# The end of a mixture-of-experts kernel: order of GpSimd's indirect DMAs, its last wait, and how the last tile's answer is formed

## The chip, the cores and the metric

The kernel runs on one core of a Trainium2 chip. The metric is the time of one execution on the device in microseconds (us), the median of a few runs. Engines are named as in the profile: PE is TensorE's matmul, PEld its weight load, DVE is VectorE, ACT is ScalarE, POOL is GpSimd, SP is SyncE; a name with a q behind it (POOLq) is that engine's sequencer.

## The reference, cut to what matters

Four residual blocks follow one another on `x` of 16 x 128 rows of 256 numbers: cross attention over a context, a slot memory, a second cross attention with 16 heads and a small feed-forward, and a mixture of experts. Only the last block matters here:

```python
scores = softmax(x @ gate_w.T)
topk_ids, topk_w = grouped_topk(scores)            # 2 of 8 experts a row, weights normed
gu = einsum('th,eih->tei', x, w13_weight)          # 512 gate and 512 up columns an expert
act = silu(gu[..., :512]) * gu[..., 512:]
out = einsum('tei,ehi->th', act * combine[:, :, None], w2_weight)
x = x + out
```

Each of the 2,048 rows gets the answers of its two experts, weighted, added to it.

## The kernel before

The expert block is worked in 39 tiles (`NT`) of 128 rows; a tile holds rows of one expert. Everything is float32. The rows of `x` are stored to `out_d`, their normed form to `xh_d` (and `early_d` for the first half), and then for tile t:

- GpSimd's `fetch(t)` (line 399) is an indirect DMA that gathers the tile's 128 normed rows, with their expert weights, into `XI[t % 4]`. It waits until PE has turned tile t - 4 (`xt_ps`) and DVE has picked that tile's weights (`picked_ok`), since both read the buffer that it fills.
- SP loads the expert's first weights, 1 MB, into `W13[t % 4]` (line 354). The second weights of all experts lie in SBUF already.
- PE's `turn_in(t)` transposes the rows (line 896, copied out by ACT line 657), `gate_up(t)` makes 32 matmuls (line 892), ACT's `gate(t)` (line 661) and DVE's `gated(t)` (line 2009) form the activations, PE's `down(t)` makes four products with the second weights (line 1188). The profile records each of these float32 products as two matmuls.
- DVE's `pick(t)` (lines 2002 and 2004) forms the weight of each row, `row_w`, out of the gathered rows.
- ACT's `answer(t)` (line 668) scales the product by `row_w` into `YO[t % 4]` and signals `y_ok`.
- GpSimd's `add(t)` (line 412) is an indirect DMA that adds the 128 rows of `YO` to their places in `out_d` in device memory. It first waits for `y_ok` and for the landing of the addition before it (semaphore `added`, 16 a landing), so that two additions to one row can't overlap.

In PE's loop a step t is `turn_in(t + 2)`, `gate_up(t + 1)`, `down(t)`. GpSimd's order in the loop is `add(t)`, then `fetch(t + 6)`, as long as there is a tile to fetch.

The last two tiles are handled apart, so that addition 38 need not wait for the landing of addition 37. `match_rows` compares their row numbers; where both hold one row, addition 37 leaves it out (`row_last`), and tile 37's answer for it is brought to tile 38 by a product with the 0/1 matrix `same`. So the end is: `down(37)`, `down(38)`, then `same_sums` (one product, line 1205, recorded at line 892) into a bank of its own; ACT's `answer(38)`; DVE's `add_matched` (line 1997), which adds the two; and `add(38)`, which waits for that (`pair_added`) and for the landing of addition 36 only.

SP waits at its end for the landing of all additions (line 355). Then the block ends: each engine runs a DRAIN, and all meet at a barrier (both shown at line 70).

Of the kernel before, what the change touches and what calls it, by code (L numbers as in the profile page):

```python
# [7 lines left out]
ALU = mybir.AluOpType  # L8
# [3 lines left out]
P = 128  # L12
B, S, D = 16, 128, 256
# [10 lines left out]
NE, INTER = 8, 512  # L24
NGRP, NPICK = 4, 2
ROW = D + NE
NT = B * S * NPICK // P + NE - 1
# [4 lines left out]
DEEP, AHEAD = 4, 6  # L32
# [36 lines left out]
def build(nc, x_d, ctx_d, ctxT_d, keep_d, fold_d, rows_d, w13_d, w2_d, xh_d, early_d, out_d):  # L69
    with ExitStack() as stack:  # L70
        def sb(name, shape, dt=F32):
            return stack.enter_context(nc.sbuf_tensor(name, shape, dt))

        def sem(name):
            return stack.enter_context(nc.semaphore(name))
# [4 lines left out]
        W13_N, W2_N = KD * 2 * INTER, INTER // P * D  # L80
        arena = sb("arena", [P, NG * LANE + 2 * 1024])
        w2e = arena[:, 0:NE * W2_N]
# [75 lines left out]
        by_query = sb("by_query", [P, 2 * D])  # L158
# [7 lines left out]
        for g in range(NG):  # L166
# [2 lines left out]
        norms = ("xh", "ch", "xh2", "xh3", "xh4")  # L169
        minus_half = sb("minus_half", [P, GB])  # L170
        mark = sb("mark", [P, 1])
        same, spread_rows = by_query[:, 0:P], by_query[:, P:2 * P]
        pair_rows, pair_hit, row_last = sb("pair_rows", [P, 2]), sb("pair_hit", [P, 2]), sb("row_last", [P, 1], mybir.dt.int32)
        warm = sb("warm", [P, GB])
        nm = [sb(f"nm{g}", [P, GB]) for g in range(NG)]
# [42 lines left out]
        e_id = sb("e_id", [P, NT], mybir.dt.int32)  # L218
# [3 lines left out]
        row_w = [sb(f"row_w{u}", [P, 1]) for u in range(DEEP)]  # L222
        row_w8 = [sb(f"row_w8{u}", [P, NE]) for u in range(DEEP)]
        at = KEEP["wih"][0]
# [5 lines left out]
        HA = [keep[:, at + INTER * n:at + INTER * n + INTER] for n in range(2)]  # L230
        YO = [spare_yo[:, D * n:D * n + D] for n in range(DEEP)]
# [20 lines left out]
        pair_ok, pair_ps, pair_known, pair_sum, pair_added = (sem(t) for t in ("pair_ok", "pair_ps", "pair_known", "pair_sum", "pair_added"))  # L252
# [5 lines left out]
        xt_ps, xt, g_ps, u_ps, silu, act_ok, y_ps, y_ok, picked_ok, added = (  # L258
            sem("e_" + t) for t in ("xt_ps", "xt", "g_ps", "u_ps", "silu", "act_ok", "y_ps", "y_ok", "picked_ok", "added"))
# [8 lines left out]
        XT_PS, Y_PS = ps[:, 4, 0:D], [ps[:, 5 + u, 0:D] for u in range(2)]  # L268
# [12 lines left out]
        def bank(k):  # L281
            return ps[:, k, :]

        ATTEND, FEED = 6, 7
# [74 lines left out]
        def _(pool):  # L359
# [24 lines left out]
            def fetch(t):  # L384
                if not t:
                    pool.wait_ge(blank_out, 48)
                    for g in range(EB // GB):
                        pool.wait_ge(stored[g], 48)
                    pool.wait_ge(weights_in, 32)
                    pool.wait_ge(routed, 1)  # L390
                if t == EARLY:
                    for g in range(EB // GB, NG):
                        pool.wait_ge(stored[g], 32)
                    pool.wait_ge(weights_in, 48)
                    pool.wait_ge(routed, 2)
                if t >= DEEP:
                    pool.wait_ge(xt_ps, t - DEEP + 1)
                    pool.wait_ge(picked_ok, t - DEEP + 1)
                pool.indirect_dma_start(out=XI[t % DEEP], out_offset=None, in_=early_d if t < EARLY else xh_d,
                                        in_offset=bass.IndirectOffsetOnAxis(ap=row_no[:, t:t + 1], axis=0)).then_inc(xi_in[t % DEEP], 16)  # L400


            def add(t):
                pool.wait_ge(y_ok, t + 1)
                if t == NT - 2:
                    pool.wait_ge(pair_known, 1)
                if t == NT - 1:
                    pool.wait_ge(pair_added, 1)
                if t:
                    pool.wait_ge(added, 16 * min(t, NT - 2))  # L410
                rows_at = row_last[:, 0:1] if t == NT - 2 else row_no[:, t:t + 1]
                pool.indirect_dma_start(out=out_d, out_offset=bass.IndirectOffsetOnAxis(ap=rows_at, axis=0),  # L412
                                        in_=YO[t % DEEP], in_offset=None, compute_op=ALU.add).then_inc(added, 16)
# [72 lines left out]
            fetch(5)  # L486
            fetch(6)
            add(0)
            add(1)
            add(2)  # L490
            fetch(7)
            fetch(8)
# [10 lines left out]
            fetch(14)  # L503
            add(8)
            for t in range(EARLY, NT):
                add(t)
                if t + AHEAD < NT:
                    fetch(t + AHEAD)


        @block.scalar
        def _(act):
# [150 lines left out]
            def answer(m, r):  # L663
                act.wait_ge(y_ps, DEEP * m + r + 1)
                act.wait_ge(picked_ok, DEEP * m + r + 1)
                if r >= DEEP:
                    act.wait_ge(added, 16 * (DEEP * m + r - DEEP + 1))
                act.activation(YO[r % DEEP], Y_PS[r % 2], ACT.Copy, scale=row_w[r % DEEP][:, 0:1]).then_inc(y_ok, 1)
# [213 lines left out]
            answer(0, NT - 3)  # L882
            gate(0, NT - 1)
            answer(0, NT - 2)
            answer(0, NT - 1)


        @block.tensor
        def _(pe):
            def mm(out, pairs):  # L890
                for k, (w, m) in enumerate(pairs):
                    ins = pe.matmul(out, w, m, start=(k == 0), stop=(k == len(pairs) - 1))  # L892
                return ins
# [283 lines left out]
            def down(m, r):  # L1177
                t = DEEP * m + r
                at = pe.value_load(e_id[0:1, bass.ds(t, 1)], min_val=0, max_val=NE - 1) * W2_N
                pe.wait_ge(act_ok, t + 1)  # L1180
                if not r:
                    pe.wait_ge(w2_in, 16 * NE)
                if r == 1:
                    pe.wait_ge(s["oq"], B)
                if r >= 2:
                    pe.wait_ge(y_ok, t - 1)
                for k in range(INTER // P):
                    ins = pe.matmul(Y_PS[r % 2], HA[r % 2][:, k * P:(k + 1) * P], w2e[:, bass.ds(at + k * D, D)],  # L1188
                                    start=(k == 0), stop=(k == INTER // P - 1))
                ins.then_inc(y_ps, 1)  # L1190
# [7 lines left out]
                pe.wait_ge(pair_ok, 1)  # L1198
                turn(bank(FEED)[:, 0:P], spread_rows).then_inc(pair_ps, 1)

            def same_sums():

                pe.wait_ge(pair_known, 1)
                pe.wait_ge(y_ok, NT - 1)
                mm(bank(FEED)[:, 0:D], [(same, YO[(NT - 2) % DEEP])]).then_inc(pair_sum, 1)

            def idle(n):

# [339 lines left out]
            tiles_of(pe, step)  # L1548
            gate_up(0, NT - 1)
            down(0, NT - 2)  # L1550
            down(0, NT - 1)
            same_sums()


        @block.vector
        def _(dve):
            settle = dve.drain
# [433 lines left out]

            def add_matched():

                dve.wait_ge(y_ok, NT)
                dve.wait_ge(pair_sum, 1)
                last = YO[(NT - 1) % DEEP]
                dve.tensor_tensor(last, last, bank(FEED)[:, 0:D], ALU.add).then_inc(pair_added, 1)

            def pick(m, r):
                t, u = DEEP * m + r, r % DEEP  # L2000
# [311 lines left out]
            tiles_of(dve, step)  # L2312
            gated(0, NT - 1)
            add_matched()


# [86 lines left out]
```

## Time and profile before

| | us |
|---|---|
| median of 3 runs | 556.96 (556.67 to 556.97) |
| the profiled execution, its own time | 557.58 |
| its span, first to last instruction | 555.8 |
| PE busy in the span | 538.8 (97%) |
| VectorE, ScalarE, GpSimd busy | 283.3, 253.9, 168.6 |

The span is the time from the first to the last instruction that the profiler recorded; the execution's own time is 1.8 us more. The mean granted clock of TensorE is 0.995 of full speed. Busy time does not count what a sequencer does by itself, such as waits, a DRAIN or the barrier.

### The profile page before, as it was taken

The page shows a single profiled execution, that of the slowest core. Times are in us where ns is not written, and L with a number is a line of the kernel's source. Part 1 is how long each engine was busy: PE and PEld are TensorE (multiplying, and loading weights), DVE is VectorE, ACT ScalarE, POOL GpSimd, SP SyncE. Part 2 cuts the span into 40 slices and gives each one's busy share as a digit, 9 for nine tenths or more (in the row PEclk, how much of TensorE's full clock was granted, in tenths as well). Part 3 has the DMA queues.
Part 4 walks back from the last instruction along what each step waited for, and adds up shares of the span by engine and source line. Part 5 has one row for each costly group of instructions (what it writes and reads, how often), then busy time and mean ns, then how long its engine had stood idle before and what let it go on. Part 6 is the DMA issues. An engine that isn't in the chain of part 4 may idle for free.

```text
span 555.8 us, 11058 instructions
## 1 busy us (share of the span) xinstructions
PE 538.8 (97%) x3967; PEld 444.4 (80%) x3968; DVE 283.3 (51%) x847; ACT 253.9 (46%) x587; POOL 168.6 (30%) x152
## 2 busy tenths in 40 slices
PE   9999999999999999999999999999999999999993
PEld 7887868777555677767776789999999999999992
DVE  4867676988452776855778775632111211121210
ACT  1344476363346766688688825622222221212220
POOL 2211000002154222342222052344435353545332
PEclk9999999999999999999999999999999999999997
DMA  8930000000010000120370567978778787777722
GB/s 326 398 134 1 2 0 2 0 2 1 38 39 0 2 2 1 42 74 1 115 303 6 208 231 257 267 208 269 235 223 258 226 255 222 256 219 258 211 28 28
DMA packets 28651, 74.30 MB, mean 134 GB/s; under 512 B 5600, under 2 KB 20320, under 8 KB 23360
## 3 DMA queue, kind: packets, MB, share of 16 engines
q1 hardware_dynamic: 14368, 57.68, 29.3%
q0 software_dynamic: 7488, 10.39, 9.5%
q10 hardware_dynamic: 6752, 5.67, 3.1%
q8 instruction: 25, 0.41, 0.3%
q14 instruction: 18, 0.15, 0.1%
HBM read 62.88 MB, written 10.85 MB: 133 GB/s over the span
## 4 chain that ended last, share of the span: by engine, by line
PE 94%; DVE 2%; ACT 2%; issue 0%; POOLq 0%; DVEq 0%; ACTq 0%; POOL 0%
PE ps L892 65%; PE ps L1188 12%; PE ps L896 10%; PE ps L1036 1%; PE ps L1045 1%; ACT ring L607 1%; PE ps L1048 1%; PE ps L1039 1%; PE ps L976 1%; PE ps L1019 1%; ACT ring L614 1%; DVE heads_out L1723 0%; POOLq L70 0%; DVE by_query L1719 0%; DVE OT L1726 0%
## 5 line engine op out<-in xcount | busy, mean ns | idle before, releaser
L892 PE MATMUL ps<-keep,arena 128*128 128x128 f32 (+2 forms) x976 | 114.9, 274 | 0.0
L892 PEld LDWEIGHTS ps<-keep,arena 128*128 128x128 f32 x976 | 112.8, 192 | 1.5 <-issue 1.1
L2009 DVE TENSOR_TENSOR keep<-keep,ps 128x512 f32<-128x512 f32 x39 | 26.8, 688 | 147.4 <-PE ps L892 134.9
L412 POOL DMA_INDIRECT out_x<-arena,row_no x38 | 59.9, 1577 | 102.5 <-DVE row_w L2004 52.0
L1188 PE MATMUL ps<-arena,keep 128*128 x312 | 73.7, 380 | 0.1
L657 ACT COPY keep<-ps 128x256 f32<-128x256 f32 x39 | 14.5, 372 | 107.4 <-PE ps L896 104.1
L371 POOL TENSOR_TENSOR ring<-arena,keep 128x512 f32<-128x512 f32 x32 | 33.4, 1049 | 98.3 <-PE ps L892 81.1
L1188 PEld LDWEIGHTS ps<-arena,keep 128*128 128x128 f32 x312 | 56.4, 190 | 6.6 <-issue 0.5
L607 ACT ACTIVATE ring<-ps,mx 128x128 f32<-128x128 f32 x192 | 52.1, 403 | 7.4 <-DVE mx L1709 6.3
L892 PE MATMUL ps<-ring,arena 128*32 128x128 f32 (+1 forms) x640 | 53.3, 349 | 1.4 <-ACT ring L614 1.3
L363 POOL TENSOR_TENSOR var_x<-var_x,minus_half 128x4 f32<-128x4 f32 x16 | 16.5, 1036 | 115.7 <-DVE var_x L1565 115.7
L892 PE MATMUL ps<-arena,keep 128*128 128x256 f32 (+1 forms) x144 | 44.2, 454 | 0.5 <-ACT arena L561 0.5
L614 ACT COPY ring<-ps 128x1024 f32<-128x1024 f32 x32 | 33.2, 1037 | 15.1 <-PE ps L896 14.5
L661 ACT ACTIVATE keep<-ps 128x512 f32<-128x512 f32 x39 | 23.3, 596 | 35.7 <-PE ps L892 35.6
L1709 DVE TENSOR_REDUCE mx<-ps 128x8 f32<-128x1024 f32 x24 | 29.2, 1216 | 19.2 <-PE ps L892 19.0
L892 PE MATMUL ps<-keep,w_first 128*128 128x128 f32 x320 | 37.7, 275 | 0.0
L896 PEld LDWEIGHTS ps<-keep,ring 128*128 128x128 f32 x256 | 28.3, 141 | 11.8 <-issue 8.2
L892 PEld LDWEIGHTS ps<-keep,w_first 128*128 128x128 f32 x320 | 36.7, 192 | 0.1
L892 PEld LDWEIGHTS ps<-ring,arena 128*32 128x32 f32 (+1 forms) x640 | 22.5, 124 | 17.6 <-issue 14.3
L892 PEld LDWEIGHTS ps<-arena,keep 128*128 128x128 f32 x144 | 26.4, 190 | 12.4 <-issue 9.5
L896 PE MATMUL ps<-keep,ring 128*128 128x128 f32 x256 | 34.2, 277 | 1.5 <-ACT ring L614 1.2
L892 PEld LDWEIGHTS ps<-OT,keep 128*128 128x128 f32 x256 | 29.8, 192 | 6.3 <-issue 3.8
(266 smaller groups left out, 816.4 us busy)
## 6 DMA issues: line engine op xcount, KB each, us to landing
arena<-in_w SPq DMA_DIRECT2D x29, 1024.0 KB, 5.1
w_first<-in_w SPq DMA_DIRECT2D x10, 1024.0 KB
arena<-in_w SPq DMA_DIRECT2D x8, 512.0 KB, 7.3
keep<-in_keep SPq DMA_DIRECT2D x1, 3115.0 KB, 21.0
ring<-in_fold SPq DMA_DIRECT2D x1, 2112.0 KB, 12.6
arena<-in_x SPq DMA_DIRECT2D x4, 512.0 KB, 10.5
arena<-in_ctxT SPq DMA_DIRECT2D x4, 512.0 KB, 7.1
out_x<-arena ACTq DMA_DIRECT2D x4, 512.0 KB, 3.1
```

Of the source, the lines that this page charges most:

```text
L363: pool.tensor_tensor(v[:, :], v[:, :], minus_half[:, :], ALU.pow).then_inc(s["rs_" + name], 1)
L371: pool.tensor_tensor(KB[u % 2], KT[g][:, t, bb * S:(bb + 1) * S].unsqueeze(1).broadcast_to([P, HT4, S]), kept("head_mask").unsqueeze(2).br ...
L412: pool.indirect_dma_start(out=out_d, out_offset=bass.IndirectOffsetOnAxis(ap=rows_at, axis=0), in_=YO[t % DEEP], in_offset=None, compute_o ...
L607: ins = act.activation(PP[u % 2][:, h, :], scores_of(u)[:, h, :], ACT.Exp, bias=mx[u % 2][:, h:h + 1], scale=1.0)
L614: act.copy(PQ[u % 2], ps[:, 4:6, :].rearrange("p t (h n) -> p (t h) n", h=4)).then_inc(s["pt"], 1)
L657: act.copy(XIT[r % 2], XT_PS.rearrange("p (k n) -> p k n", k=KD)).then_inc(xt, 1)
L661: act.activation(HA[r % 2], ps[:, 2 * (r % 2), :], ACT.Silu).then_inc(silu, 1)
L892: ins = pe.matmul(out, w, m, start=(k == 0), stop=(k == len(pairs) - 1))
L896: return pe.transpose(out, t, ident)
L1188: ins = pe.matmul(Y_PS[r % 2], HA[r % 2][:, k * P:(k + 1) * P], w2e[:, bass.ds(at + k * D, D)], start=(k == 0), stop=(k == INTER // P - 1))
L1709: dve.tensor_reduce(mx[u % 2][:, :], scores_of(u), AXX, ALU.max, negate=True).then_inc(s["neg"], 1)
L2009: dve.tensor_tensor(HA[r % 2], HA[r % 2], ps[:, 2 * (r % 2) + 1, :], ALU.mult).then_inc(act_ok, 1)
```

## The change

Three places change. In GpSimd's loop the gather `fetch(t + 6)` stands ahead of `add(t)` instead of behind it. Behind the loop GpSimd gets a wait for the landing of all 39 additions, as SP has one. And the last tile's answer is formed otherwise: the product with `same` goes between the third and the fourth product of the last `down`, ACT's `answer(38)` is left out, and DVE copies the product with `same` to SBUF (`matched`, a part of a buffer that is free by then) and then forms `Y * row_w + matched` in one instruction straight from PSUM. `add(38)` no longer waits for `y_ok`, only for `pair_added` and addition 36.

```diff
         def add(t):
-            pool.wait_ge(y_ok, t + 1)
+            if t < NT - 1:
+                pool.wait_ge(y_ok, t + 1)
...
             for t in range(EARLY, NT):
-                add(t)
                 if t + AHEAD < NT:
                     fetch(t + AHEAD)
+                add(t)
+            pool.wait_ge(added, 16 * NT)
...
             answer(0, NT - 2)
-            answer(0, NT - 1)
...
-            def same_sums():
-                pe.wait_ge(pair_known, 1)
-                pe.wait_ge(y_ok, NT - 1)
-                mm(bank(FEED)[:, 0:D], [(same, YO[(NT - 2) % DEEP])]).then_inc(pair_sum, 1)
+            def last_down():
+                at = pe.value_load(e_id[0:1, NT - 1:NT], min_val=0, max_val=NE - 1) * W2_N
+                pe.wait_ge(act_ok, NT)
+                pe.wait_ge(y_ok, NT - 2)
+                for k in range(INTER // P):
+                    if k == INTER // P - 1:
+                        pe.wait_ge(pair_known, 1)
+                        pe.wait_ge(y_ok, NT - 1)
+                        mm(bank(FEED)[:, 0:D], [(same, YO[(NT - 2) % DEEP])]).then_inc(pair_sum, 1)
+                    ins = pe.matmul(Y_PS[(NT - 1) % 2], HA[(NT - 1) % 2][:, k * P:(k + 1) * P], w2e[:, bass.ds(at + k * D, D)],
+                                    start=(k == 0), stop=(k == INTER // P - 1))
+                ins.then_inc(y_ps, 1)
...
             down(0, NT - 2)
-            down(0, NT - 1)
-            same_sums()
+            last_down()
...
             def add_matched():
-                dve.wait_ge(y_ok, NT)
                 dve.wait_ge(pair_sum, 1)
-                last = YO[(NT - 1) % DEEP]
-                dve.tensor_tensor(last, last, bank(FEED)[:, 0:D], ALU.add).then_inc(pair_added, 1)
+                dve.tensor_copy(matched, bank(FEED)[:, 0:D])
+                settle()
+                dve.wait_ge(y_ps, NT)
+                dve.wait_ge(added, 16 * (NT - DEEP))
+                dve.scalar_tensor_tensor(YO[(NT - 1) % DEEP], Y_PS[(NT - 1) % 2], row_w[(NT - 1) % DEEP][:, 0:1], matched,
+                                         ALU.mult, ALU.add).then_inc(pair_added, 1)
```

## Rows read from the trace of the kernel before

**Rows 1.** Page: busy time by engine, the chain by engine, one group's idle time

```profile
PE 538.8 (97%) x3967; PEld 444.4 (80%) x3968; DVE 283.3 (51%) x847; ACT 253.9 (46%) x587; POOL 168.6 (30%) x152
...
PE 94%; DVE 2%; ACT 2%; issue 0%; POOLq 0%; DVEq 0%; ACTq 0%; POOL 0%
...
L1188 PE MATMUL ps<-arena,keep 128*128 x312 | 73.7, 380 | 0.1
```

**Rows 2.** Chain that ended last, its final pieces (start us, length us, what)

```profile
542.17 3.47 PE ps L1188 x16
...
546.17 0.43 DVE arena L1997
...
546.63 0.61 POOL out_x L412
547.24 1.86 POOLq L70
```

**Rows 3.** Timeline of the end (start us, length us, instruction, idle before it, releaser)

```profile
532.06 0.16 DVE L2002 TENSOR_TENSOR row_w<-tile_hot,keep 128x8 f32<-128x8 f32 x1
532.21 1.56 POOL L412 DMA_INDIRECT out_x<-arena,row_no  x1 [3.01 <-DMA out_x<-arena,row_no]
...
536.86 1.55 POOL L412 DMA_INDIRECT out_x<-arena,row_no  x1 [3.09 <-DMA out_x<-arena,row_no]
...
541.33 1.56 POOL L412 DMA_INDIRECT out_x<-arena,row_no  x1 [2.92 <-DMA out_x<-arena,row_no]
...
543.94 0.47 ACT L668 ACTIVATE arena<-ps,row_w 128x256 f32<-128x256 f32 x1 [2.92 <-PE ps L1188]
...
545.47 0.59 PE L892 MATMUL ps<-arena,by_query 128*128 128x256 f32 x2
...
545.69 1.55 POOL L412 DMA_INDIRECT out_x<-arena,row_last  x1 [2.80 <-DMA out_x<-arena,row_no]
...
547.55 1.56 POOL L412 DMA_INDIRECT out_x<-arena,row_no  x1 [0.30 <-issue]
```

**Rows 4.** Waits of SP's queue, 540 to 556 us (total us, times, longest)

```profile
SPq L70 <- DMA out_x<-arena,row_no: 29.9, 1, 29.9
SPq L70 <- PEq L70: 4.3, 1, 4.3
```

**Rows 5.** Line 70, the block's end (ns min/median/max, first and last start us)

```profile
L70 POOLq EVENT_SEMAPHORE  x2: 17/17/17, 555.6 to 555.7; - x2
...
L70 POOLq DRAIN  x1: 8425/8425/8425, 547.1 to 547.1; - x1
L70 SPq COMPARE_BRANCH  x1: 41/41/41, 551.3 to 551.3; - x1
```

**Rows 6.** Timeline of POOL alone, 510 to 529.6 us

```profile
522.02 1.57 POOL L412 DMA_INDIRECT out_x<-arena,row_no  x1 [2.72 <-DVE row_w L2004]
523.90 1.02 POOL L399 DMA_INDIRECT keep<-normed,row_no  x1 [0.30 <-issue]
527.62 1.57 POOL L412 DMA_INDIRECT out_x<-arena,row_no  x1 [2.71 <-DMA out_x<-arena,row_no]
```

**Rows 7.** Line 354, SP's loads of expert weights, 480 to 540 us

```profile
L354 SPq DMA_DIRECT2D arena<-in_w x6: 332/333/333, 482.4 to 521.1; - x6
...
DMA to landing us min/median/max: 4.8/4.9/5.1
```

**Rows 8.** DVE groups by shape (us busy, mean ns, idle before)

```profile
L1615 DVE SCALAR_TENSOR_TENSOR arena<-ps,sm,arena 128x256 f32<-128x256 f32 x16 | 7.0, 476 | 4.1 <-PE ps L892 4.0
...
L1733 DVE TENSOR_TENSOR arena<-arena,ps 128x256 f32<-128x256 f32 x16 | 6.6, 410 | 7.0 <-PE ps L892 7.0
```

**Rows 9.** Line 2391, the program's start: DRAINs

```profile
L2391 DVEq DRAIN  x1: 10/10/10, 0.1 to 0.1; - x1
...
L2391 POOLq DRAIN  x1: 171/171/171, 0.3 to 0.3; - x1
```

**Rows 10.** Page, POOL's root of four numbers a partition

```profile
L363 POOL TENSOR_TENSOR var_x<-var_x,minus_half 128x4 f32<-128x4 f32 x16 | 16.5, 1036 | 115.7 <-DVE var_x L1565 115.7
```

More of the change, by code:

```diff
@@ L171, in build @@
         mark = sb("mark", [P, 1])
-        same, spread_rows = by_query[:, 0:P], by_query[:, P:2 * P]
+        same, spread_rows, matched = by_query[:, 0:P], by_query[:, P:2 * P], by_query[:, 2 * P:2 * P + D]
         pair_rows, pair_hit, row_last = sb("pair_rows", [P, 2]), sb("pair_hit", [P, 2]), sb("row_last", [P, 1], mybir.dt.int32)
```

## Prediction

> **What bounds the kernel now.** I read the page first: PE is busy 97% of the span, is 94% of the chain that ended last, and its groups have next to no idle time before them [rows 1]. So up to its last matmul the time is PE's, and nothing that the change does on another engine shortens it. What is left is the time behind PE. The chain's last pieces give it: the last 16 down matmuls end at 542.17 + 3.47 = 545.64, ScalarE and VectorE have the last answer ready at 546.17 + 0.43 = 546.60, and then come two pieces of GpSimd to 549.10 [rows 2]. The chain stops there, 6.7 us short of the span's end at 555.8, so the timeline and the sequencers' rows have to tell the rest. In the timeline the reader is to see that additions 34 to 37 start at 532.21, 536.86, 541.33 and 545.69, each released by the landing of the one before, and that addition 38 starts at 547.55, directly behind the 1.55 us that GpSimd spends on 37 [rows 3]. SP's waits say when the last one lands: SP leaves its wait at 551.3, and then waits once more for 4.3 us, at the barrier [rows 4, 5]. That view names PE's sequencer, but PE's last matmul ended at 546.06 [rows 3]; the one that came late is GpSimd, whose DRAIN began at 547.1 and took 8.425 us, to 555.55 [rows 5]. It is 0.25 us more from there to the span's end.
>
> So behind PE's end lie four stretches: the last answer (to 546.60), GpSimd's queue (to 547.55), addition 38 on its way (to 551.3), and 4.25 us of which only GpSimd's DRAIN is the owner. The change touches all four.
>
> **Gathers ahead of additions.** Before, the order is add 31, gather 37, add 32, gather 38, add 33; after, it is gather 37, add 31, gather 38, add 32, add 33. Gathers and additions still take turns; each gather takes the place of the one before it, one turn of 5.6 us earlier [rows 6]. Does anyone wait for a gather? Gather 38 is issued at 523.90 and the first that reads it is VectorE at 532.06, 8.2 us later [rows 3, 6]: no. Does an addition come later, because a gather now stands in front of it? The gather takes 1.02 us of GpSimd directly behind an addition, and GpSimd then idles 2.71 us until that addition has landed [rows 6]; the gather stays within this gap. The order costs nothing as long as that landing is later than the gather's issue. If that cover were gone, it would cost 1.02 + 0.30 = 1.3 us once.
>
> One small thing is gained: addition 32 no longer has a gather behind it in the DMA queue. From 32 to 33 it takes 527.62 - 522.02 = 5.60 us, from 33 to 34 without a gather 532.21 - 527.62 = 4.59 [rows 3, 6]. But the first also has a 1 MB weight load in the way, issued at 521.1 and 4.9 us on its way to about 526.0 [rows 7], which stays. The bounds are 0 (all is the load's) and 1.0 us (all is the gather's). Since the load alone covers 4.0 of the 5.6 us, I take 0.1. Additions 33 to 37 hang on landings [rows 3], so that this passes through to 37, and to 38.
>
> **The last answer.** PE makes the same 18 matmuls behind each other and ends at 546.06 as before; two of them change places [rows 3]. The product with `same` needs tile 37's answer, ready at 543.94 + 0.47 = 544.41 [rows 3]; with 3.47 / 16 = 0.217 us a matmul the three products ahead of it last until 542.17 + 14 x 0.217 = 545.2 [rows 2], so PE doesn't stall. ScalarE's 0.47 us and VectorE's 0.43 us in a row give way to a copy and one VectorE instruction. The copy starts when the product with `same` is out, about 545.7. Its price isn't in the trace at this shape; I take 0.41 to 0.48 from the two rows of 128x256 out of PSUM [rows 8], so it ends by 546.2, about when PE does. The last instruction has ScalarE's form of work, a scale and an add out of PSUM, 0.476 us [rows 8]: from about 546.2 to 546.7, or 546.8 with the pipeline's settling. That is 0.1 to 0.2 us later than 546.60, not earlier. It is hidden: GpSimd can't start addition 38 before it is through with 37, at 545.69 + 1.55 + 0.30 = 547.55 [rows 3]. The cover is some 0.8 us. I count nothing; without the cover it costs 0.2.
>
> **GpSimd's wait at its end.** It adds one wait that is over at 551.3, when SP's is [rows 5]. Nothing is queued behind it on GpSimd but the DRAIN, which moves from 547.1 to 551.3. The question is only how long the DRAIN then takes. The trace has two DRAINs of GpSimd: 8.425 us with two additions on their way [rows 5], and 0.171 us at the start, with none [rows 9]. From below I bound it by the second; from above by the first, whole (551.3 + 8.4). What I can work out of the first: GpSimd's own work ended at 547.55 + 1.56 = 549.11 [rows 3], the last landing was 551.3, the DRAIN's end 555.55. So 6.44 us are behind its own work and 4.25 us behind the landing. I take the value of the row that is nearest in state, with nothing in flight: 0.17 us. Then the barrier opens at 551.3 + 0.17, and the span ends 0.25 us later, at 551.7: 4.1 us less.
>
> Here a page of the Trainium skill bears on it. "VectorE: DVE Perf Modes", section "The DRAIN you can't avoid", says that the DRAINs of a program's frame are some 12 ns each on all five engines; the 10 ns of VectorE's at the start agree, GpSimd's 171 ns and 8,425 ns don't [rows 5, 9]. By 12 ns the estimate would be another 0.16 us lower.
>
> **The sum.** Order of gathers -0.1, last answer 0, DRAIN -4.1: -4.2 in the span. The profiled execution took 557.58 for a span of 555.8; it lies 0.62 above the median of 556.96, so I take the difference from the median: 552.8 us.
>
> **Rivals.**
>
> *The DRAIN ends a fixed time behind the last landing.* If GpSimd learns late of a landing, or has 4.25 us of closing work for it, then the end stays 551.3 + 4.25 + 0.25, and the wait in front of it changes nothing: 556.9 with the 0.1. For it speaks that the DRAIN was 2.2 us into its time, with GpSimd's engine idle, when the landing came, and still took 4.25 us [rows 3, 5]; a DRAIN that only watches for landings would have ended at once. Against it, nothing but the short row at the start [rows 9].
>
> *The DRAIN is work of its own length, and the change starts it later.* It has 6.44 us of work from the time that GpSimd is free, whatever the DMAs do; they land within it. Put behind the landing it ends at 551.3 + 6.44 = 557.74 and the span at 558.0: 2.2 us slower, 559.2. It decides from the point where the work that is left at 551.3 is over 4.25 us. For it speaks that GpSimd has issued 78 DMAs here (a gather and an addition for each of 39 tiles) against none at the start, so the two rows differ in more than what is in flight; against it, that nothing in the trace shows such work.
>
> Beside it: the Trainium skill, "Perfetto Trace Analysis", section "Sequencer-only Instruction (DRAIN, etc)", says that the profile shows such an instruction from when its waits are met, so that the 8.425 us would be execution. By that alone all of it would move: 551.3 + 8.425 + 0.25 = 560.0, 4.2 us slower, 561.1. The row at hand overlaps 1.56 us of GpSimd's other work [rows 3, 5], so I take 6.44.
>
> *Only the additions' chain moves.* Addition 37 starts 1.28 us behind its answer (545.69 against 544.41), a backlog that gathers may have a part in. If the new order ends it, 38 starts at the earliest behind its answer, 546.8 and a little, for 547.55: 0.6 us. With a DRAIN that follows the landing this gives 556.4.
>
> **How the numbers follow.** The short DRAIN 0.45, the fixed time behind the landing 0.29, work of its own length 0.24, the chain alone 0.02. About 0.2%, 1.1 us, is what a measurement of this kernel can tell from no change. The first case is faster, the second and fourth the same, the third slower: 0.45, 0.31, 0.24. The likeliest gives 552.8, with a range of its own from 552.2 (the additions' 0.6 us on top) to 553.8 (a DRAIN that costs one short operation of GpSimd's software, 1.04 us [rows 10], instead of 0.17). Both signs hold much, so the range reaches from 552.2 to the third case's 559.2; what it leaves out is a DRAIN that moves whole.
>
> **What would show it.** In the changed profile GpSimd's DRAIN should start at about 551.2 and take 0.2 us, and SP's second wait should fall from 4.3 us to under 0.5. If the DRAIN starts there and takes 4.2 or 6.4 us, the second or third case holds. PE should end within 0.1 us of 546.06 with no new gap in its last 18 matmuls, VectorE's copy lie ahead of 546.3 and its last instruction end near 546.7, and addition 38 start at 547.4 to 547.6, still behind 37. A gap of PE at `turn_in`, or additions further apart than 5.6 us, would mean that the gathers' order costs something. What makes the prediction wrong is first of all the DRAIN.

## The result, and the profile after

The changed kernel takes 558.93 us (median of 8 runs, 558.38 to 559.41), the kernel before 556.96 beside it (8 runs, 556.41 to 557.24): a ratio of 1.0036 with an interval of 1.0025 to 1.0047. It is 2.0 us slower; 4.2 us faster was forecast. Ratios here and below are worked out from the executions, not from the two medians. Further down, two executions of e10 (562.5 us) that ran in a slower state are left out of its ratio but stand in its median.

The profiled execution of after has a span of 557.0 us. It runs 1.0 us ahead of that of before from a place that the change doesn't touch: addition 0, which stands ahead of the changed loop in both, starts at 336.54 against 337.55, and PE's last matmul ends at 545.03 against 546.06. In the traces of the experiments addition 0 starts anywhere from 336.3 to 338.5. So I compare times from PE's end. First the end of the timeline of after (start us, length us, instruction, idle before it, releaser):

```profile
540.99 1.89 PE L1189 MATMUL ps<-arena,keep 128*128 x8
...
542.72 1.46 PE L1212 MATMUL ps<-arena,keep 128*128 x6
...
544.01 0.59 PE L893 MATMUL ps<-arena,by_query 128*128 128x256 f32 x2
...
544.44 0.59 PE L1212 MATMUL ps<-arena,keep 128*128 x2
544.59 1.56 POOL L413 DMA_INDIRECT out_x<-arena,row_last  x1 [2.90 <-DMA out_x<-arena,row_no]
544.64 0.42 DVE L2003 COPY by_query<-ps 128x256 f32<-128x256 f32 x1 [2.70 <-PE ps L893]
545.22 0.48 DVE L2007 SCALAR_TENSOR_TENSOR arena<-ps,row_w,by_query 128x256 f32<-128x256 f32 x1 [0.15 <-PE ps L1212]
546.45 1.56 POOL L413 DMA_INDIRECT out_x<-arena,row_no  x1 [0.30 <-issue]
```

PE's last 18 matmuls follow one another without a gap. The copy takes 0.42 us, the last instruction 0.48 and ends at 545.70, 0.67 behind PE's end (before 0.54). Addition 38 starts 1.42 us behind PE's end (before 1.49), still 0.30 behind 37. All this is the same within 0.15 us [rows 3]. The gathers stand ahead of the additions as the change has them. Here additions 31 and 32 with gather 38 between them, where before gather 38 came behind addition 32 [rows 6]:

```profile
515.57 1.59 POOL L413 DMA_INDIRECT out_x<-arena,row_no  x1 [2.75 <-DVE row_w L2015]
517.46 0.99 POOL L399 DMA_INDIRECT keep<-normed,row_no  x1 [0.30 <-issue]
521.11 1.59 POOL L413 DMA_INDIRECT out_x<-arena,row_no  x1 [2.66 <-DMA out_x<-arena,row_no]
```

The difference comes behind PE's end, in the block's end (line 70: ns min/median/max, first and last start us):

```profile
L70 POOLq EVENT_SEMAPHORE  x2: 17/17/17, 556.9 to 556.9; - x2
...
L70 SPq COMPARE_BRANCH  x1: 41/41/41, 550.2 to 550.2; - x1
L70 POOLq COMPARE_BRANCH  x1: 41/41/41, 550.2 to 550.2; - x1
L70 POOLq DRAIN  x1: 6430/6430/6430, 550.4 to 550.4; - x1
```

GpSimd's wait ends with SP's at 550.2, the last landing. Its DRAIN then starts, at 550.4, and takes 6.43 us with nothing in flight, to 556.8. Before, it took 8.425 us, of which 1.99 lay beside GpSimd's own last instruction: 6.44 behind that [rows 3, 5]. So it looks like the same work, which now begins behind the landing instead of 2.2 us ahead of it. SP's waits, 540 to 558 us, tell the same: its second wait, at the barrier, is 6.6 us for 4.3 [rows 4].

```profile
SPq L70 <- DMA out_x<-arena,row_no: 29.8, 1, 29.8
SPq L70 <- PEq L70: 6.6, 1, 6.6
```

### The profile page after: what moved, and what is told of

Read it like the earlier page. It is cut to its first block, busy times and chain, and to the rows that moved or that the text cites. A ratio compares the mean times of both kernels' runs of the same rounds, so it can differ in the third digit from the quotient of the medians.

```text
span 557.0 us, 11059 instructions
## 1 busy us (share of the span) xinstructions
PE 537.7 (97%) x3967; PEld 443.7 (80%) x3968; DVE 283.9 (51%) x848; ACT 253.4 (45%) x586; POOL 168.4 (30%) x152
## 4 chain that ended last, share of the span: by engine, by line
PE 61%; DMA 27%; issue 6%; ACT 2%; DVE 2%; POOL 1%; ACTq 0%; DVEq 0%; POOLq 0%
PE ps L893 44%; DMA out_x<-arena,row_no 27%; PE ps L897 9%; PE ps L1189 2%; PE ps L1037 1%; PE ps L1046 1%; ACT ring L609 1%; PE ps L1049 1%; PE ps L1040 1%; PE ps L977 1%; PE ps L1020 1%; POOL out_x L413 1%; ACT ring L616 1%; DVE heads_out L1731 0%; PE ps L1118 0%
## 5 line engine op out<-in xcount | busy, mean ns | idle before, releaser
L1189 PE MATMUL ps<-arena,keep 128*128 x304 | 71.9, 380 | 0.1
L1189 PEld LDWEIGHTS ps<-arena,keep 128*128 128x128 f32 x304 | 54.9, 190 | 6.4 <-issue 0.3
L893 PEld LDWEIGHTS ps<-arena,keep 128*128 128x128 f32 x144 | 26.4, 190 | 12.4 <-issue 9.5
```

## The experiments

What was open: is the wait the whole loss, and what is a DRAIN's length made of? Each kernel is compared with the kernel before on the same chip, whose median there was 556.77 us for e1 to e4, 556.58 for e5 to e8, 556.92 for e9 and e10, 556.84 for e11 and e12. From e6 on the executions of a kernel spread over 6 us and more, so that its median says little; the text below says how they lie.

| run | median us (lowest to highest, runs) | ratio to before (95% interval) |
|---|---|---|
| e1_no_end_wait | 556.95 (555.98 to 557.66, 11) | 0.9997 (0.9986 to 1.0007) |
| e2_wait_only | 559.21 (558.64 to 559.76, 6) | 1.0040 (1.0025 to 1.0054) |
| e3_drain_once | 553.85 (553.29 to 554.82, 4) | 0.9938 (0.9919 to 0.9957) |
| e4_drain_each | 580.00 (578.06 to 583.83, 6) | 1.0408 (1.0381 to 1.0435) |
| e5_more_dmas | 559.25 (558.55 to 559.85, 5) | 1.0045 (1.0032 to 1.0058) |
| e6_before_four_drains | 553.62 (552.43 to 559.94, 12) | 0.9967 (0.9936 to 0.9997) |
| e7_after_four_drains | 554.18 (552.92 to 559.80, 12) | 0.9985 (0.9956 to 1.0013) |
| e8_no_wait_four_drains | 553.25 (551.80 to 559.68, 12) | 0.9967 (0.9938 to 0.9996) |
| e9_before_drain_28 | 557.51 (552.93 to 560.09, 12) | 0.9986 (0.9958 to 1.0015) |
| e10_no_wait_drain_28 | 557.71 (552.76 to 562.48, 12) | 0.9979 (0.9949 to 1.0009) |
| e11_drain_once_wait | 556.27 (554.51 to 562.31, 12) | 0.9996 (0.9972 to 1.0020) |
| e12_no_wait_drain_once | 553.64 (552.95 to 559.01, 12) | 0.9962 (0.9939 to 0.9985) |

### Which part costs: the change without its wait, and the wait alone

```diff
             for t in range(EARLY, NT):
                 if t + AHEAD < NT:
                     fetch(t + AHEAD)
                 add(t)
-            pool.wait_ge(added, 16 * NT)
```

> The changed kernel without GpSimd's wait at its end; gathers ahead, product within the last down products and VectorE's last answer stay. Theory 1 (the wait is the whole loss, because it puts a DRAIN of 6.43 us behind the landing instead of beside it): 556.9 us, within 0.3 of the kernel before, the DRAIN over 8 us long again and ending 6.4 us after GpSimd's last DMA instruction. Rival (the gathers' order or the new last answer cost something too): 557.5 us or more.

```diff
                 if t + AHEAD < NT:
                     fetch(t + AHEAD)
+            pool.wait_ge(added, 16 * NT)
```

> The kernel before with GpSimd's wait at its end alone. Theory 1: the whole loss, 558.9 to 559.2 us, the DRAIN 6.4 us long and starting at about 551.3. Rival (the wait costs only together with the other parts): under 558.5 us.

Without the wait the change makes no difference that can be measured (0.9997); the wait alone costs all of it (1.0040). Line 70 of the one without the wait, and then of the kernel before with the wait alone:

```profile
L70 POOLq DRAIN  x1: 8868/8868/8868, 546.2 to 546.2; - x1
```

```profile
L70 POOLq COMPARE_BRANCH  x1: 41/41/41, 550.0 to 550.0; - x1
L70 POOLq DRAIN  x1: 6430/6430/6430, 550.2 to 550.2; - x1
```

In the first GpSimd's last instruction ends at 547.10 + 1.56 = 548.66 and the DRAIN at 555.1: 6.4 us behind it, as before. In the second it is 6.430 us long to the nanosecond, as in the changed kernel. So the order of the gathers and the new last answer are together worth nothing that can be measured, and the loss is the wait's.

### What a DRAIN's length is made of: one in the middle, one behind each addition

```diff
                 add(t)
+                if t == 20:
+                    pool.drain()
                 if t + AHEAD < NT:
                     fetch(t + AHEAD)
```

> The kernel before with one more DRAIN on GpSimd, behind addition 20, when it has issued 47 of its 78 indirect DMAs. Theory A (the DRAIN goes once through each DMA that GpSimd has issued since its last DRAIN, 6.43 us / 78 = 0.082 us each): 3.9 us for the DRAIN in the middle, 2.6 us for the one at the end (31 DMAs), which then ends at about 551.7, so 553.1 us. Theory B (a DRAIN behind any indirect DMA has a fixed 6.4 us): both 6.4 us, 557 us or more. Theory C (the length follows what is in flight): the one in the middle ends with the landing of addition 20, the one at the end is as before, 557 us.

```diff
                 add(t)
+                if t < NT - 3:
+                    pool.drain()
                 if t + AHEAD < NT:
                     fetch(t + AHEAD)
```

> The kernel before with a DRAIN on GpSimd behind each addition from 9 to 35. Theory A: the first takes 25 x 0.082 = 2.1 us, the others about 0.2 us (two DMAs each), the one at the end 0.25 us (three DMAs); the program then ends with SP's wait for the last landing, 4.1 us earlier: 552.9 us. Theory B: 27 x 6.4 us on GpSimd, whose turn becomes some 9.6 us for PE's 5.5: 650 us or more. Theory C: each ends with the landing of the addition in front of it, the one at the end is as before: 557 us.

With one DRAIN in the middle the kernel is 3 us faster than before (four executions). The DRAIN in the middle (line 508) and line 70 of this run:

```profile
L508 POOLq DRAIN  x1: 6704/6704/6704, 456.0 to 456.0; - x1
...
L70 POOLq DRAIN  x1: 5281/5281/5281, 547.5 to 547.5; - x1
L70 SPq COMPARE_BRANCH  x1: 41/41/41, 551.5 to 551.5; - x1
```

The DRAIN at the end has 31 DMAs left and ends at 552.8, 3.5 us behind GpSimd's last instruction (549.26) for 6.44. A fixed length, theory B, is out. Theory A is right in its direction but not in its numbers: 2.6 us were expected, and the DRAIN in the middle took 6.70 us instead of 3.9.

A DRAIN behind each addition makes the kernel 23 us slower. No theory had foreseen that (552.9, 650 and 557 us). Line 508, the DRAINs in the loop, the one at the end, and then the waits of 340 to 580 us (total us, times, longest):

```profile
L508 POOLq DRAIN  x27: 4028/4985/10144, 393.8 to 566.5; - x27
...
L70 POOLq DRAIN  x1: 5432/5432/5432, 576.3 to 576.3; - x1
```

```profile
POOL keep L399 <- DMA out_x<-arena,row_no: 68.7, 17, 8.4
...
PE ps L898 <- DMA keep<-normed,row_no: 18.7, 5, 4.6
```

Each DRAIN begins beside the addition in front of it and is over only when that has landed: the gather behind it waits for the addition's landing (68.7 us), and in the end PE waits for gathers (18.7 us). Theory C has this half right: a DRAIN does wait for what is in flight. But the one at the end isn't "as before": with three DMAs on its list it ends at 576.34 + 5.43 = 581.77, 0.16 us behind the last landing. The landings that the trace has say how long behind a landing the others end: 1.07 us with 25 DMAs on the list, 0.12 with two, 0.07 to 0.08 with one.

So neither theory alone. What fits all DRAINs so far is a picture of two rounds through the list of DMAs that GpSimd has issued since its last DRAIN, 0.041 us a DMA in each, where the second begins only when the last has landed. With 78 DMAs a round is 3.2 us: before, the first ended at 549.11 + 3.2 = 552.3, behind the landing at 551.3, and the second at 555.5 [rows 3, 5]. With 31 the first round (1.3 us) is over ahead of the landing, and the DRAIN ends a round behind it: 551.5 + 1.3 = 552.8. The one in the middle fits too: addition 20 landed at 460.75 and the DRAIN ended at 462.72, 1.97 us later, and a round through 47 is 1.93. No row shows the rounds themselves; what the rows show is the times. The next runs were to test this.

### More DMAs on the list

```diff
             spread_keys(31)
+            for n in range(16):
+                pool.dma_start(spare_d[n:n + 1, :], blank[0:1, 0:D]).then_inc(spare_out, 16)
             fetch(0)
```

> The kernel before with 16 more DMAs of GpSimd, each of one row of 1 KB into a place that nothing reads, while GpSimd is idle ahead of its first gather. The theory after the first four runs (a DRAIN goes twice through the list of the DMAs issued since the last DRAIN, 0.041 us each time for each, and begins its second round only when the last has landed): 94 DMAs, 2 x 94 x 0.041 = 7.7 us from GpSimd's last DMA instruction to the DRAIN's end, against 6.4; 558.2 us. Rival (it counts rows, 16 more of 9,984): 6.4 us and no change, 556.9 us.

Line 70:

```profile
L70 POOLq DRAIN  x1: 9410/9410/9410, 547.6 to 547.6; - x1
```

GpSimd's last instruction ended at 548.32 + 1.57 = 549.89, the DRAIN at 557.0: 7.1 us for 6.44. So 16 rows more among 9,984 make it 0.66 us longer, 0.041 us a DMA: it doesn't go by rows alone. But each of these counts half as much as an indirect one, which the expectation (7.7) had not foreseen. They differ from the others in two respects, plain and of one row instead of 128, and the run can't tell which of the two halves the price. The run is also slower than its DRAIN explains, 2.7 us by the medians for 0.66. Of the 1.4 us between the two profiled executions, PE's later end has 0.45 and the later start of addition 38 behind it 0.3; why they are late stays open.

### A shorter list at the end, with and without the wait

Four more DRAINs, behind the gather, so that it flies beside the addition:

```diff
                 add(t)
                 if t + AHEAD < NT:
                     fetch(t + AHEAD)
+                if t in (14, 20, 26, 31):
+                    pool.drain()
```

> The kernel before with four more DRAINs on GpSimd, behind the gather that follows additions 14, 20, 26 and 31. The theory: they go through 36, 12, 12 and 10 DMAs and end 1.5, 0.5, 0.5 and 0.45 us behind the landing that they wait for; the one at the end has 8 left and ends 0.37 us behind the last landing; 553.0 us. Rival (each holds up the next addition, and the additions are late at the end): additions 37 and 38 over 1 us later than before, 554 us or more.

The same in the changed kernel, where the gather stands ahead of the addition; first with its wait, then without:

```diff
                 if t + AHEAD < NT:
                     fetch(t + AHEAD)
+                if t in (15, 21, 27, 32):
+                    pool.drain()
                 add(t)
             pool.wait_ge(added, 16 * NT)
```

> The changed kernel, GpSimd's wait at its end kept, with four more DRAINs on GpSimd, ahead of additions 15, 21, 27 and 32. The theory: the wait costs one round through the 7 DMAs that are left, 0.3 us, and the time of its own instructions, 0.2 us: 553.4 us. Rival (the wait has a cost of its own that isn't the list's): 554.5 us or more.

> The same without GpSimd's wait at its end. The theory: the DRAIN ends 0.33 us behind the last landing, 552.9 us, 0.4 us under the one with the wait. Rival: as far above as there, or no difference between the two.

Line 70 of the kernel before with four DRAINs, of the changed one with the wait, and of the changed one without it:

```profile
L70 POOLq DRAIN  x1: 4257/4257/4257, 548.1 to 548.1; - x1
L70 SPq COMPARE_BRANCH  x1: 41/41/41, 552.0 to 552.0; - x1
```

```profile
L70 POOLq COMPARE_BRANCH  x1: 41/41/41, 550.4 to 550.4; - x1
L70 POOLq DRAIN  x1: 616/616/616, 550.6 to 550.6; - x1
```

```profile
L70 POOLq DRAIN  x1: 4337/4337/4337, 545.6 to 545.6; - x1
L70 SPq COMPARE_BRANCH  x1: 41/41/41, 549.6 to 549.6; - x1
```

For the DRAIN at the end the theory holds in each. With 8 DMAs left the DRAIN ends at 552.4, 0.4 us behind SP's wait; with 7 at 549.9, 0.3 behind it; and with 7 behind the wait it takes 0.616 us, two rounds of 7 x 0.041. The DRAINs in the loop of these three runs agree. By the landings in the traces they end 1.52 to 1.56 us behind the gather in front of them with 36 or 37 DMAs on the list, 0.53 with 12 and 0.45 with 10; 1.5, 0.5 and 0.45 were expected. So with a short list the wait costs 0.2 us for its own step and a round of 0.3; the medians, 554.18 with it and 553.25 without, can't be told apart by their intervals.

But the rival is true as well, in some executions. Of the 12 of e6, nine lie from 552.4 to 554.5 and three from 559.1 to 559.9; seven of e7 go up to 554.2 and five lie from 558.5 to 559.8; eight of e8 go up to 554.4, and four lie from 557.0 to 559.7. The three profiled executions are all of the lower groups. What happens in the others the next pair shows.

### One DRAIN late in the loop

```diff
                 add(t)
                 if t + AHEAD < NT:
                     fetch(t + AHEAD)
+                if t == 28:
+                    pool.drain()
```

> The kernel before with one more DRAIN on GpSimd, behind the gather that follows addition 28. The theory: it goes through 64 DMAs and ends 2.7 us behind the landing that it waits for; addition 29 is 3 us late, which is made up by addition 33, since an addition behind a weight load lands behind it anyway; the DRAIN at the end has 14 DMAs left and ends 0.61 us behind the last landing: 553.2 us. Rival (an addition that is late misses its turn between two weight loads, and all later ones are a turn of 5.5 us late): 558 to 559 us in some executions, as with four DRAINs.

In the changed kernel without the wait, at the same place:

```diff
                 if t + AHEAD < NT:
                     fetch(t + AHEAD)
+                if t == 29:
+                    pool.drain()
                 add(t)
-            pool.wait_ge(added, 16 * NT)
```

> The changed kernel without GpSimd's wait at its end and with one more DRAIN, ahead of addition 29. The theory: 65 DMAs in it and 13 left at the end, 0.57 us behind the last landing: 553.1 us, the same as the kernel before with one DRAIN in this place. Rival: 558 to 559 us in some executions.

Executions fall in two groups, in the first kernel four from 552.9 to 554.3 and eight from 557.3 to 560.1, in the second three up to 553.6, seven from 557.3 to 558.3 and two at 562.5. So most came out as the rival said, and not at the theory's 553.2 and 553.1. The profiled ones, 558.12 and 558.15, are of the upper groups. Timeline of POOL in the first, additions 28 to 30:

```profile
498.90 1.57 POOL L412 DMA_INDIRECT out_x<-arena,row_no  x1 [2.12 <-DVE row_w L2006]
...
507.87 1.57 POOL L412 DMA_INDIRECT out_x<-arena,row_no  x1 [6.08 <-issue]
...
516.12 1.57 POOL L412 DMA_INDIRECT out_x<-arena,row_no  x1 [5.36 <-DMA out_x<-arena,row_no]
```

Addition 29 starts 9.0 us behind 28 instead of 5.6; 30, which waits for its landing, comes another 8.25 us later. SP issues a 1 MB weight load at 509.1 (line 354 of this run), while 29 is on its way. The DMA queues show what comes of that (packets, MB, share of 16 engines); q1 is SP's load in packets of 8 KB, q0 GpSimd's, a packet of 1 KB for each row of an addition. First 499 to 502 us, when addition 28 is issued, then 511 to 514 us:

```profile
q1 hardware_dynamic: 113, 0.93, 100.1%
```

```profile
q1 hardware_dynamic: 110, 0.90, 78.1%
q0 software_dynamic: 104, 0.11, 22.5%
```

The 128 rows of addition 28 move behind the load in front of it, in 1.2 us (502.3 to 503.5). Those of 29 begin at 510.0, together with the next load, and take turns with its packets one for one: they need 4.7 us, to 514.7. By then the load behind it is issued (514.63), and 30 gets its turn only after that one, from 518.8. So the late addition has lost a turn. Additions 30 to 32 start 9.7 to 10.6 us behind their answers, as they do in the profiled executions of e10 and e11 (9.9 to 10.1); in the kernel before it is 4.4 to 4.5, in the profiled ones of the lower groups (e3, e6, e7, e8) 4.2 to 5.6. In this execution additions 37 and 38 start at 549.80 and 551.65, 4.1 us later than before [rows 3], and the program's end moves with them. What decides whether an execution loses the turn stays open.

The DRAINs do what the theory says also here. The one in the loop ends 2.8 us behind the landing of its gather (64 DMAs; 2.7 were expected), the one at the end 0.6 us behind the last landing (14 DMAs: 550.1 + 5.97 = 556.1, SP's wait at 555.5), in the second kernel 0.57 (13 DMAs).

### The price of the wait with a list of 31, and the best version

The kernel with one DRAIN behind addition 20, now with the wait at its end:

```diff
                 if t + AHEAD < NT:
                     fetch(t + AHEAD)
+            pool.wait_ge(added, 16 * NT)
```

> The kernel before with one more DRAIN behind addition 20, as in the run that gained by it, and with GpSimd's wait at its end. The theory: the wait moves the first round of the last DRAIN, 31 x 0.041 = 1.3 us, from beside the last addition's flight to behind its landing, and adds 0.15 us of its own; so it costs 1.4 us here, not 2.2, and the DRAIN takes 2.6 us: 555.2 us against 553.8 without it. Rival (the wait costs 2.2 us whatever the list holds): 556.0 us.

The changed kernel without its wait, with that one DRAIN:

```diff
                 add(t)
-            pool.wait_ge(added, 16 * NT)
+                if t == 20:
+                    pool.drain()
```

> The changed kernel without GpSimd's wait at its end and with one DRAIN behind addition 20. The theory: 30 DMAs are left at the end, 1.27 us behind the last landing; the gathers' order and the last answer make no difference that can be measured: 553.6 us. Rival (an addition misses its turn between two weight loads): 557 us or more in some executions.

Line 70 of the first and of the second:

```profile
L70 POOLq COMPARE_BRANCH  x1: 41/41/41, 555.1 to 555.1; - x1
L70 POOLq DRAIN  x1: 2581/2581/2581, 555.2 to 555.2; - x1
```

```profile
L70 POOLq DRAIN  x1: 6583/6583/6583, 547.2 to 547.2; - x1
L70 SPq COMPARE_BRANCH  x1: 41/41/41, 552.5 to 552.5; - x1
```

With 31 DMAs and nothing in flight the DRAIN takes 2.58 us: 31 x 0.0832. Together with 6.430 us for 78 and 0.616 for 7 this is a line, 0.043 us + 0.0819 us a DMA. Since their last DRAIN GpSimd has issued nothing but DMAs in the runs with 31 and 7; in those with 78 its other instructions of the whole program (74 in the kernel before) come on top. All three fit one line, so only the DMAs count. The DRAIN of this run ends 2.8 us behind the landing for 1.3 without the wait, so that the wait costs 1.5 us here, close to the theory's 1.4. With the full list the same reckoning gives 2.3 us (6.6 behind the last landing for 4.3), of which the clock shows 2.0 to 2.4. By the clock alone this pair doesn't decide: the 12 executions reach from 554.5 to 562.3, the profiled one (559.86) with late additions as in the pair before, and the lower five, 554.5 to 555.1, lie about 1 us above the 553.85 without the wait.

Both kernels with one DRAIN behind addition 20 and no wait beat the two that were compared: 0.9938 (0.9919 to 0.9957) from the kernel before, 0.9962 (0.9939 to 0.9985) from the changed one, whose 12 executions fall in two groups too, seven up to 553.9 and five from 555.8 to 559.0. The first has only four executions, none of an upper group; with the DRAIN in the same place e11 has seven of 12 from 555.98 up, so more executions may well make its gain smaller.

## Why the prediction was wrong

- *What bounds the kernel; the four stretches behind PE's end*: right. PE's last matmuls take as long as before; PE's end moved only by the 1.0 us that came from ahead of the changed loop. The loss lies in the fourth stretch, GpSimd's DRAIN.
- *Gathers ahead of additions, -0.1*: right within what can be seen. The gathers are issued one turn earlier, 0.30 us behind the addition in front. From addition 32 to 33 it takes 526.48 - 521.11 = 5.37 us, 0.2 less than before. The changed kernel without its wait is at 0.9997, so that the 0.1 drowns in the spread.
- *The last answer, 0*: right. It is ready 0.13 us later, as worked out, and hidden: GpSimd gets to addition 38 only 0.75 us later.
- *GpSimd's wait, the DRAIN then 0.17 us*: this step failed. "I take the value of the row that is nearest in state, with nothing in flight" took the wrong sense of state. The row at the start had neither a DMA in flight nor one issued before it; the DRAIN behind the wait, with none in flight but 78 issued, took 6.43 us. In its place the runs show a DRAIN whose length goes by the DMAs issued since the last one, so that it belongs beside the flight of the last DMAs, not behind it.
- *The rivals*: the third way that I had worked out, 6.44 us of work from the time that GpSimd is free, is what happened: 559.2 us worked out, 558.93 measured. The range held the result only because it was stretched over both signs, to that case. I had named what spoke for it, 78 DMAs against none, and gave it 0.24. Its words "they land within it" hold for 78 DMAs; with a short list the DRAIN does wait for the landing. The rival with a fixed time behind the landing is out: that time was 0.07 to 4.8 us without a wait, by the list and by when GpSimd is free. The chain of additions didn't move: 37 starts 1.20 us behind its answer, for 1.28.
- *The sums*: one bound is 0.1 too high. 552.8 + 1.04 - 0.17 is 553.7, not 553.8; nothing hangs on it.
- *The two pages of the Trainium skill that the prediction weighed*: "Perfetto Trace Analysis", section "Sequencer-only Instruction (DRAIN, etc)", says that such an instruction's window is its execution; behind the wait the row agrees, 6.43 us with no landing left to wait for, though the 8.425 us of before also held 1.99 us of GpSimd's other work. The 12 ns that the Trainium skill's "VectorE: DVE Perf Modes", section "The DRAIN you can't avoid", gives for a DRAIN of the program's preamble and postamble are no price for GpSimd's DRAIN at the block's end: 6.43 us behind 78 indirect DMAs.

## What to carry to other kernels

GpSimd's closing DRAIN was part of the path here, since it issues DMAs to the end. In such a kernel read its length from where the engine's own work ends, and compare it between places with few and with many DMAs issued, not only with none in flight. A wait in front of such a DRAIN takes away the cover under which it works; a DRAIN earlier in the program shortens the last one, but holds up its engine until the DMAs in flight have landed, so it belongs where a late DMA doesn't lose a turn. And where only one row prices a term, ask in how many respects the two states differ before taking it for the nearest.

## What the runs showed of the hardware that was not expected

- GpSimd's DRAIN takes 0.082 us for each indirect DMA that GpSimd has issued since its last DRAIN (6.430 us for 78, 2.581 for 31, 0.616 for 7, nothing in flight), whether these have landed long ago or not. With DMAs in flight and a list of up to 64 it ends half of that, 0.041 us a DMA and 0.04 us more, behind the last landing (2.8 us for 64, 2.0 for 47, 1.3 for 31, 0.53 for 12, 0.12 for two). With 78 it was still at work from before the landing, and ended 6.44 us behind GpSimd's last instruction. Sixteen plain DMAs of one row added 0.041 us each; whether they count half for being plain or for their one row stays open.
- An addition of 128 rows of 1 KB moves in 1.2 us behind a 1 MB load of SP and in 4.7 us beside one (e9, additions 28 and 29).
- The additions keep to one of several steady rhythms in the same loop. In the kernel before an addition starts about 4.5 us behind its answer until the last tiles, which have no load beside them (addition 37 had 1.28 us of it left). In the profiled run of the kernel before with the wait alone it is 0.3 us for additions 27 to 37. After a lost turn it is 10 us. What decides which one an execution falls into stays open.
